# Gated linear attention on one core: the three biases of the first batch in four column groups, k's low weights on GpSimd, the first batch in a new order

### What does this kernel compute?

```python
xn = _ln(x, ln_w, ln_b)
q = xn @ Wq + bq
k = xn @ Wk + bk + (1.0 - src_mask) * -1000000.0
q = softmax(q.reshape(b, t, h, dh), axis=-1)          # over a head's features
k = softmax(k.reshape(b, t, h, dh), axis=1)           # over the tokens
v = ((xn @ Wv + bv) * src_mask).reshape(b, t, h, dh)
att = einsum('bnhd,bnhl->bhdl', k, v)
y = einsum('bnhd,bhdl->bnhl', q, att).reshape(b, t, d)
scale, shift = split((silu(emb) @ W_emb + b_emb)[:, None, :], 2, axis=2)
hh = _ln(y, ln2_w, ln2_b) * (1.0 + scale) + shift
return x + silu(hh) @ W_out + b_out
```

### Which lines change?

The bias of each of k, v and q is now worked out in two steps. Four matmuls, one for each block of 128 rows of the weights, go to four column groups of TensorE, each with a 32-column copy of ln_b as its stationary operand, and leave four partial rows, each repeated on 32 partitions. ScalarE copies them to SBUF (into `mod_all`, unused at that time), and a second product with `quarters`, which is one on lane 0 of each group of 32 and zero elsewhere, sums the four: one float32 matmul for a row, four of one column for k's column. The second steps and the largest magnitudes of v and q stand inside the k product of batch 0.

The low part of k's weights, two calls of a VectorE function before, is now a subtraction on GpSimd, from a scaled copy that ScalarE writes over the raw weights. ScalarE scales and splits q's weights ahead of k's exponentials, and no longer behind them. VectorE works out v's scale, in fewer steps, ahead of k's output. The attention products of batch 0 stand ahead of the turn for the modulation's top. The statistics of x for batch 2 follow `y_out` of batch 0, the turns of x for batch 2 follow k's turns of batch 1, and the first quarter of batch 2's k product stands ahead of batch 1's last y product.

```diff
-        ATT_BANK, SIDE_BANK, COND_BANK, BK_BANK = bank[0], bank[7], bank[4], bank[5]
+        ATT_BANK, SIDE_BANK, COND_BANK, BK_BANK = bank[0], bank[7], bank[4], bank[7]
+        PART_BANK = {"k": bank[7], "v": bank[4], "q": bank[5]}
+        PART_ROWS = {"k": mod_all[:, 0, :], "v": mod_all[:, 1, :], "q": mod_all[:, 0, :]}
         EMB_BANK, BQ_BANK = bank[1], bank[2]
...
+                if i > 1 and i + 1 < B:
                     for t in range(NT):
                         turn_x(i + 1, t)
                 for f in range(NF):
...
                         turn_x(1, t)
                     load_x(2)
                 else:
+                    if i == 1:
+                        for t in range(NT):
+                            turn_x(2, t)
                     for t in range(NT):
                         turn_h(i - 1, t)
                     load_mod(i)
...
             rstd_of_x0(0)
+            nc.gpsimd.memset(quarters[:], 0.0).then_inc(quarters_clear, 1)
+            pool.wait_ge(quarters_clear, 1)
+            for b in range(NF):
+                nc.gpsimd.memset(quarters[b * P // NF:b * P // NF + 1, :], 1.0).then_inc(quarters_ready, 1)
+                pool.wait_ge(quarters_ready, b + 1)
             rstd_of_x0(1)
+            nc.gpsimd.memset(att_hi[:], 0.0).then_inc(zero_ready, 1)
+            nc.gpsimd.memset(att_lo[:], 0.0).then_inc(zero_ready, 1)
...
                     pool.wait_ge(whi_ready, NF * n + f + 1)
-                    pool.wait_ge(wscaled_ready, NF * (n - 1) + f + 1)
+                    pool.wait_ge(wscaled_ready, NF * n + f + 1)
                     nc.gpsimd.tensor_tensor(lo[:, f, :], raw[:, f, :], hi[:, f, :], ALU.subtract).then_inc(done, 1)
...
             def first_body():
+                weight_low("k", wk_raw, wk_hi, wk_lo, wlo_ready)
                 weight_low("v", wv_scaled, wv_hi, wv_lo, wvqlo_ready)
-                for f in range(NF):
-                    k_low(0, f)
+                weight_low("q", wq_scaled, wq_hi, wq_lo, wvqlo_ready)
+                k_low(0, 0)
+                k_low(0, 1)
                 rstd_of_x(1)
-                weight_low("q", wq_scaled, wq_hi, wq_lo, wvqlo_ready)
+                k_low(0, 2)
+                k_low(0, 3)
                 for t in range(NT):
                     x_low(1, t)
                 for t in range(NT):
                     q_low(0, t)
+                weight_low("o", wo_raw, wo_hi, wo_lo, wolo_ready)
+                k_low(1, 0)
+                k_low(1, 1)
                 rstd_of_x(2)
+                k_low(1, 2)
+                rstd_of_y(slice(0, NT), NT, 0)
+                k_low(1, 3)
+                for t in range(NT):
+                    x_low(2, t)
                 pool.wait_ge(bias_loaded, 16 * 3)
                 residual(0)
-                for t in range(NT):
-                    x_low(2, t)
-                k_low(1, 0)
-                k_low(1, 1)
-                rstd_of_y(slice(0, NT), NT, 0)
-                k_low(1, 2)
-                k_low(1, 3)
-                weight_low("o", wo_raw, wo_hi, wo_lo, wolo_ready)
...
+            def bias_part(m):
+                act.wait_ge(part_done[m], 1)
+                if m == "q":
+                    act.wait_ge(bk_done, 1)
+                nc.scalar.activation(PART_ROWS[m], PART_BANK[m][:], ACT.Copy).then_inc(part_ready[m], 1)
+
             x_normalise(0, 0)
             x_normalise(0, 1)
+            act.wait_ge(par_ready, 1)
+            nc.scalar.activation(lnb_cols[:], par[:, ROW["ln_b"]:ROW["ln_b"] + NF].unsqueeze(2).to_broadcast([P, NF, P // NF]),
+                                 ACT.Copy).then_inc(lnb_ready, 1)
...
             weight_hi("k", wk_raw, wk_hi)
-            act.wait_ge(par_ready, 1)
-            nc.scalar.activation(lnb_wide[:], par[:, ROW["ln_b"]:ROW["ln_b"] + NF].unsqueeze(2).to_broadcast([P, NF, P]),
-                                 ACT.Copy).then_inc(lnb_ready, 1)
+            bias_part("k")
+            weight_scaled("k", wk_raw, wk_raw)
+            bias_part("v")
             mask_penalty(0)
-            for f in range(NF):
-                weight_hi("v", wv_raw, wv_hi, (f,))
-                weight_scaled("v", wv_raw, wv_scaled, (f,))
+            bias_part("q")
+            for m, raw, scaled, hi in (("v", wv_raw, wv_scaled, wv_hi), ("q", wq_raw, wq_scaled, wq_hi)):
+                for f in range(NF):
+                    weight_hi(m, raw, hi, (f,))
+                    weight_scaled(m, raw, scaled, (f,))
...
             def first_body():
                 k_parts(0)
-                weight_hi("q", wq_raw, wq_hi)
-                weight_scaled("q", wq_raw, wq_scaled)
...
             top_of_row("v")
-            weight_low("k", wk_raw, wk_hi, wk_lo, (2, 3))
             weight_power(w_pow["v"], w_inv["v"], top_in_bank("v"))
             ln_scaling("v")
             top_everywhere("v")
+            dve.wait_ge(bk_done, 1)
+            nc.vector.tensor_tensor(bk_col[:], BK_BANK[:, 0:NF], par[:, ROW["bk"]:ROW["bk"] + NF], ALU.add).then_inc(bk_ready, 1)
+            dve.wait_ge(bk_ready, 1)
+            nc.vector.tensor_scalar(bk_shift[:], bk_col[:], EXP_SHIFT, None, ALU.add).then_inc(bk_ready, 1)
             weight_max("q", wq_raw)
             unscaling("k")
             dve.wait_ge(condact_ready, 2)
...
             def first_body():
+                top_of_row("q")
+                weight_power(w_pow["q"], w_inv["q"], top_in_bank("q"))
+                ln_scaling("q")
+                top_everywhere("q")
+                unscaling("q")
+                dve.wait_ge(bias_loaded, 16 * 3)
+                v_scaling()
                 for f in range(NF):
                     k_out(0, f)
-                top_of_row("q")
-                dve.wait_ge(bk_done, 2)
-                nc.vector.tensor_tensor(bk_col[:], BK_BANK[:, 0:NF], par[:, ROW["bk"]:ROW["bk"] + NF], ALU.add).then_inc(bk_ready, 1)
-                dve.wait_ge(bk_ready, 1)
-                nc.vector.tensor_scalar(bk_shift[:], bk_col[:], EXP_SHIFT, None, ALU.add).then_inc(bk_ready, 1)
                 dve.wait_ge(bk_ready, 2)
                 k_biases(0, 0)
                 k_biases(0, 1)
-                weight_power(w_pow["q"], w_inv["q"], top_in_bank("q"))
-                ln_scaling("q")
-                top_everywhere("q")
-                unscaling("v")
-                unscaling("q")
-                dve.wait_ge(bias_loaded, 16 * 3)
-                v_scaling()
                 for t in range(NT):
                     x_statistics(1, t)
                 x_moments(1)
-                v_out(0, 0)
+                for t in range(NT):
+                    v_out(0, t)
                 dve.wait_ge(bq_done, 1)
                 nc.vector.tensor_tensor(bq_all[:], BQ_BANK[:], bq_all[:], ALU.add).then_inc(bq_ready, 1)
-                v_out(0, 1)
+                weight_max("o", wo_raw)
                 v_low(0, 0)
-                v_out(0, 2)
+                modulation()
                 v_low(0, 1)
-                v_out(0, 3)
+                q_out_max(0, 0)
                 v_low(0, 2)
-                weight_max("o", wo_raw)
+                q_out_max(0, 1)
                 v_low(0, 3)
-                modulation()
-                q_out_max(0, 0)
-                q_out_max(0, 1)
+                q_out_max(0, 2)
                 q_total(0, 0)
-                q_out_max(0, 2)
+                q_out_max(0, 3)
+                q_total(0, 1)
+                k_inverse(0)
+                attention_out(0)
                 top_of_row("mod")
-                q_total(0, 1)
-                q_out_max(0, 3)
-                k_inverse(0)
+                q_total(0, 2)
+                attention_low(0)
                 weight_power(w_pow["o"], w_inv["o"], top_in_bank("mod")[:, 2:3])
                 nc.vector.tensor_scalar(w_scale["o"], w_inv["o"], 2.0 ** 13, None, ALU.mult).then_inc(wscale_ready, 1)
-                attention_out(0)
-                q_total(0, 2)
-                attention_low(0)
                 unscaling("o")
                 top_everywhere("mod")
                 q_total(0, 3)
                 q_inverse(0)
-                for t in range(NT):
-                    x_statistics(2, t)
-                x_moments(2)
                 h_scaling()
                 k_out(1, 0)
                 k_out(1, 1)
...
                     y_out(0, t)
+                for t in range(NT):
+                    x_statistics(2, t)
+                x_moments(2)
...
-            def bk_columns(columns):
-                for f in columns:
-                    for b in range(NF):
-                        pe.wait_ge(wk_loaded[b], 16)
-                        last = nc.tensor.matmul(BK_BANK[:, f:f + 1], wk_raw[:, b, f * P:(f + 1) * P],
-                                                par[:, ROW["ln_b"] + b:ROW["ln_b"] + b + 1], start=(b == 0), stop=(b == NF - 1))
+            def bias_part(m, raw):
+                for b in range(NF):
```

(122 more changed lines are left out.)

### What does the profiler show before the change?

How to read it: one execution, slowest core, us unless ns; L and a number is a source line. 1 busy time by engine, 2 the same in 40 slices (tenths; PEclk the granted TensorE clock), 3 DMA queues, 4 the chain that set the end, 5 groups by cost and what they waited for, 6 DMA issues and landing times.

```text
span 808.6 us, 13671 instructions
## 1 busy us (share of the span) xinstructions
PE 783.3 (97%) x4761; PEld 406.6 (50%) x4761; DVE 715.2 (88%) x1392; ACT 493.6 (61%) x1168; POOL 399.4 (49%) x401
## 2 busy tenths in 40 slices
PE   6999898999999999999999999999999999999986
PEld 5445444454545545454555545455554545555452
DVE  5798999989898898989989898998889899898995
ACT  4478575675847566584746659474766847472651
POOL 1273955454535446453545546344554544354642
PEclk9999999999999999999999999999999999999999
DMA  8846857767668776756768676775868576483635
GB/s 316 287 83 127 183 100 183 139 143 167 121 163 158 169 150 146 163 115 177 147 167 156 159 142 131 168 146 161 152 170 142 138 160 135 118 157 92 123 61 157
DMA packets 292558, 122.72 MB, mean 152 GB/s; under 512 B 267820, under 2 KB 268536, under 8 KB 292488
## 3 DMA queue, kind: packets, MB, share of 16 engines
q1 hardware_dynamic: 292352, 121.74, 67.2%
q10 hardware_dynamic: 136, 0.10, 0.1%
HBM read 38.90 MB, written 16.84 MB: 69 GB/s over the span
## 4 chain that ended last, share of the span: by engine, by line
PE 82%; DVE 11%; ACT 3%; issue 2%; DMA 1%; POOL 1%; POOLq 0%; DVEq 0%; ACTq 0%; SPq 0%
PE bank L1213 78%; ACT q L602 1%; PE bank L1290 1%; DVE yhat L920 1%; DVE v_lo L905 1%; DVE y_stats L980 1%; DVE yhat L975 1%; PE bank L1245 1%; DMA hT<-xh_split 1%; DVE x_stats L722 1%; DVE yhat L913 1%; DVE kT L887 1%; PE bank L1238 0%; PE bank L1301 0%; DVE v L900 0%
## 5 line engine op out<-in xcount | busy, mean ns | idle before, releaser
L1213 PE MATMUL bank<-wo_hi,hT 128*128 128x512 f16 x512 | 156.3, 380 | 3.7 <-DMA hT<-xh_split 2.8
L1213 PE MATMUL bank<-wv_hi,xT 128*128 128x512 f16 x512 | 155.9, 381 | 3.4 <-DVE yhat L975 3.4
L1213 PE MATMUL bank<-wq_hi,xT 128*128 128x512 f16 x512 | 155.2, 379 | 0.6 <-DVE v L900 0.5
L582 ACT ACTIVATE kT<-kT,k_bias 128x512 f32<-128x512 f32 x64 | 45.6, 713 | 167.7 <-DVE k_bias L896 167.7
L415 POOL TENSOR_TENSOR kq_split<-kT,kq_split 128x512 f16<-128x512 f32 x64 | 81.1, 1275 | 131.7 <-ACT kq_split L589 131.5
L1213 PE MATMUL bank<-xT,wk_hi 128*128 128x512 f16 x480 | 143.3, 380 | 0.0
L602 ACT ACTIVATE q<-q,q_bias 128x64 f32<-128x64 f32 x512 | 128.7, 333 | 23.8 <-DVE q_bias L935 23.4
L419 POOL TENSOR_TENSOR kq_split<-q,kq_split 128x512 f16<-128x512 f32 x64 | 74.2, 1159 | 113.0 <-ACT kq_split L606 113.0
L411 POOL TENSOR_TENSOR xh_split<-h,xh_split 128x512 f16<-128x512 f32 x63 | 78.9, 1262 | 58.6 <-ACT xh_split L577 58.6
L1213 PE MATMUL bank<-wv_lo,xT 128*128 128x512 f16 x256 | 97.5, 381 | 0.0
L1213 PE MATMUL bank<-wo_lo,hT 128*128 128x512 f16 x256 | 97.3, 380 | 0.0
(11 more groups left out here) (180 smaller groups left out, 1501.6 us busy)
## 6 DMA issues: line engine op xcount, KB each, us to landing
xin<-in_x SPq DMA_DIRECT2D x15, 1024.0 KB, 5.4
out<-xin SPq DMA_DIRECT2D x15, 1024.0 KB, 5.0
mod_all<-mod_rows_scratch SPq DMA_DIRECT2D x16, 512.0 KB, 4.1
mask_raw<-in_mask_BxSx_fk SPq DMA_DIRECT2D x16, 256.0 KB, 5.6
xin<-in_L_cond_W_emb SPq DMA_DIRECT2D x2, 1024.0 KB, 14.4
xin<-in_x SPq DMA_DIRECT2D x4, 256.0 KB, 3.9
h<-in_L_cond_Wk SPq DMA_DIRECT2D x4, 256.0 KB, 5.8
q<-in_L_cond_Wv SPq DMA_DIRECT2D x1, 1024.0 KB, 8.2
```

The costliest lines, as they stand in the source:

```text
L582: nc.scalar.activation(kT[:, f, :], kT[:, f, :], ACT.Exp, bias=k_bias[:, f:f + 1], accum_out=k_sum[:, f:f + 1]).then_inc(kexp_ready, 1)
L1213: last = nc.tensor.matmul(dst, left, right, start=(n == 0), stop=(n == len(pairs) - 1))
```

### How long did it take before?

| | |
|---|---|
| time, median of 3 runs | 808.98 us (808.13 to 809.22) |
| the profiled execution's own time | 810.41 us |
| its span | 808.6 us |
| TensorE busy | 783.3 us (97%) |
| VectorE busy | 715.2 us (88%) |
| ScalarE busy | 493.6 us (61%) |
| GpSimd busy | 399.4 us (49%) |
| mean granted clock of TensorE | 0.994 |
| share of TensorE in the chain that ended last | 82% |

### What happened to the run time?

Change in run time: -0.81%.

| | before | after |
|---|---|---|
| time, median | 809.1 us (808.13 to 809.24, 4 runs) | 802.57 us (801.69 to 802.76, 4 runs) |
| ratio to before | | 0.9919, 95% interval 0.9903 to 0.9934 |
| profiled execution, its span | 810.41 us, 808.6 us | 802.43 us, 800.5 us |
| TensorE busy | 783.3 us | 773.7 us |
| VectorE busy | 715.2 us | 713.9 us |

The change makes the kernel 6.5 us faster, 0.8%. The spans differ by 8.1 us, mostly because the profiled execution of before was 1.3 us above its median.

A forecast was written before the change was run, and what follows sets the result against it. TensorE, hardly idle, was taken to bound the kernel, so what the first batches give back reaches the end. 8 us from the biases plus 6 from waits made 14 us, giving 795 us, range 789 to 802.

The forecast's parts named there:

- The bias work: TensorE's bias work for k, v and q in batch 0: 14.5 us would become 6.3, a gain of 8.2 us.
- k's low weights on GpSimd: Batch 0: four blocks take 4.87 us, ready near 25 us while k's high product runs to 28, so no wait.
- The old waits: TensorE's waits for yhat (3.4 us) and qT (2.6 us) with clock losses: 8.5 us in all, 7 expected back.
- The new waits: New waits on ScalarE, about 1 us, to be taken off the 7 us expected back from yhat and qT.
- The way to a slower time: Early ScalarE chain starves v and q products and turns for over 14 us, ending near 812; slower had chance 0.06.

### Why was the prediction wrong?

The main cause of the outcome: the first batches start later ones only as early as VectorE's chain allows, and while TensorE works on batch 1 VectorE is busy 26.93 of 27 us, slowed by GpSimd beside it. In every trace, before and after, the output product of batch 0 starts when the turned h of that chain lands: at 113.14 us before and at 105.07 after, 8.1 us earlier. TensorE reached q of batch 1 13.8 us earlier than before and attention of batch 1 only 8.0 us earlier. Of 14 us forecast, 6.5 us were measured (809.1 to 802.57 us), outside the range of 789 to 802 us.

- **The bias work.** The prediction put the saving at 8.2 us and v's product of batch 0 at 32.5 us. The rows give 14.45 to 7.05 us, a saving of 7.4, and v's product starts at 31.49, no longer at 40.93. This step was right but for 0.8 us, though in part by two misses that offset each other: the three first steps took 4.06 us, not 2.7, and the three second steps 2.99, not 3.6. Its gain is real, but not whole at the end: with 5.3 us of idle float32 matmuls ahead of v of batch 0 the kernel took 805.3 us, 2.8 us more.
- **k's low weights on GpSimd.** The prediction had them ready near 25 us, with no wait for TensorE. They end at 24.43 us, and TensorE waits for none of them.
- **The old waits.** The prediction counted 8.5 us in the waits for `yhat` (VectorE's output of y, whose banks TensorE needs again) and `qT` (the turned q) with their clock losses, and 7 of them back. TensorE's lead over the kernel before grew by 5.0 us between q of batch 0 and q of batch 1, and between attention of batch 1 and v of batch 2 by 3.9: 8.9 us for the 7 forecast. The second part came as forecast, 2.6 us of waiting for qT and the clock. In the first the wait for yhat fell only from 3.4 to 1.5 us; 1.5 us came from two waits for the modulation's top row (0.9 and 0.6), which the prediction did not count, and 1.4 us from the clock (v of batch 1 took 10.37 us, not 11.73).
- **The new waits: the step that failed.** "Less about 1 us of new waits on ScalarE": the lead fell back by 8.3 us (5.8 in batch 1, 2.5 in batch 2), in waits for VectorE's v, 5.6 us in four waits, with a granted clock of 0.57 over the 4 us behind two of them. Of 8.9 us of old waits given back, 0.6 us were left. The prediction took what the first batches give back to reach the end because TensorE hardly idles, and added up TensorE's work and waits as if the engine that served it had room. VectorE had none: it was busy 22.92 of 23 us in the same stretch before. That TensorE comes too early there was shown by giving it 3.45 us of idle matmuls ahead of q of batch 1: 801.54 us, no more than without them. With VectorE's statistics of batch 2 cut to 32 columns, and no other engine's work, the kernel took 800.22 us, 2.4 us less.
- **Two parts of the diff were credited with the gain from the waits, and neither has it.** With the statistics of x for batch 2 put back ahead of h's scale the kernel took 799.87 us, 2.7 us less: their move behind y's output costs time. VectorE's short two-input instructions for k's biases ran beside GpSimd's low weights of Wout, at up to 1.08 us in place of 0.16. With the first block of batch 2's k product put back the kernel took 803.05 us, 0.5 us more and within the noise; its 2.6 us for qT came back, and attention of batch 2 began at the same time.
- **The way to a slower time** that the prediction named was a ScalarE chain ahead of v's weights. ScalarE was not late: v's first product needed no wait. The engine pair to look at was VectorE and GpSimd: with GpSimd's residual of batch 0 cut to 32 columns, and nothing else changed, the kernel took 798.69 us, 3.9 us less (most of batch 0's output then lacks b_out, so this is a measurement and no remedy). The change had moved this residual behind k's and x's low parts, beside VectorE's modulated tiles; no run put GpSimd's old order back.

A further 0.7 us of lead (9.35 to 8.67) went in batch 7, where TensorE waited 0.50 us for one turn of q that took 4.82 us to land. Four of the six other kernels with the change show a wait of 0.4 to 0.6 us at the same place, and the kernel before does not. Why this transfer is late stays open, and so does whether a place for GpSimd's residual and x's low parts of batch 2 exists that keeps their results and meets none of VectorE's two-input instructions; no run tried one.

### What carries over to other kernels?

When the busiest engine is to gain in a start-up stretch, add up the next busiest engine over the same stretch first. TensorE had 8.5 us of waits to give back, but VectorE had 0.1 us of idle time in 23 where TensorE depends on it, so a wait removed ahead of that stretch came back in it as another. Then look at what stands beside that engine's long rows: shortening one GpSimd stretch was worth more here than filling TensorE's waits.

### What was not expected of the hardware?

- Very short VectorE instructions with two SBUF inputs suffer most beside GpSimd: 128x2 elements take 0.16 us alone and 1.07 or 1.08 us beside a subtraction on GpSimd, and the 128x512 ones go from 0.70 to 1.6 us each. One SBUF input is no safety in every form: the scaling of the modulation's rows (128x128, two of them) took 0.48 us with GpSimd idle and 1.69 us beside its subtraction. The statistics of y, beside such subtractions or not, took 0.67 to 0.70 us in all 64 tiles of the kernel before.
- GpSimd is slowed as well: its four subtractions take 4.51 us for k's weights and 6.29 us for x's low parts in batch 1, where VectorE's modulated tiles run beside them.
- 3.45 us of idle matmuls kept the granted clock at 1.00 from 96 to 100 us, where two waits of 2.3 and 2.0 us had left 0.57. What the clock gave went into the wait for the turned h, 1.9 us, so it bought little time here.
